# A new order of the work of one period in a software pipeline over sequences

**Profiler page.** One profiled execution on the slowest core, in us unless ns is written; L12 is line 12 of the kernel. 1 busy time (PEld: TensorE's weight loads), 2 busy tenths in 40 slices (PEclk: granted clock), 3 DMA queues, 4 the chain that ended last, 5 costly groups with the idle time before them and its releaser, 6 DMA issues. The chain is left out here.

```text
span 2182.8 us, 46586 instructions
## 1 busy us (share of the span) xinstructions
PE 1943.9 (89%) x15392; PEld 1667.0 (76%) x15392; DVE 1298.2 (59%) x4387; ACT 1147.0 (53%) x2638; POOL 800.7 (37%) x702
## 2 busy tenths in 40 slices
PE   3899589999989899998989999994799999999997
PEld 3896357767777777777777776773699999999997
DVE  4221548787787878778777878763344444444442
ACT  2553446565566556565666656541445445445452
POOL 4100113344443434343443434433144434444444
PEclk9999669999999999999999999996799999999999
DMA  9851300100101100010100010012678787787784
GB/s 240 177 122 38 80 8 21 32 28 24 32 27 30 29 28 27 27 30 26 33 27 28 28 31 28 24 32 66 169 188 187 176 193 184 177 195 179 181 194 90
DMA packets 211699, 187.41 MB, mean 86 GB/s; under 512 B 52532, under 2 KB 192792, under 8 KB 211544
## 3 DMA queue, kind: packets, MB, share of 16 engines
q1 hardware_dynamic: 179480, 157.11, 26.9%
q0 software_dynamic: 32112, 29.23, 8.9%
HBM read 140.31 MB, written 48.09 MB: 86 GB/s over the span
## 5 line engine op out<-in xcount | busy, mean ns | idle before, releaser
L1578 POOL DMA_INDIRECT out<-task_out,task_ids x159 | 268.3, 1687 | 388.5 <-DVE task_out L1511 326.7
L1131 POOL DMA_INDIRECT dispatched<-rows,dest x192 | 268.4, 1398 | 315.3 <-DVE rows L845 256.6
L1620 PE MATMUL psum<-task_w,task_hidden 128*128 128x192 f32 x1908 | 318.9, 326 | 0.5 <-DVE task_out L1509 0.5
L1620 PEld LDWEIGHTS psum<-task_w,task_hidden 128*128 128x128 f32 x1908 | 308.9, 190 | 0.8 <-issue 0.8
L1290 PE MATMUL psum<-back_t,w 96*128 96x273 f32 x1024 | 249.0, 396 | 0.0
L1290 PEld LDWEIGHTS psum<-back_t,w 96*128 96x128 f32 x1024 | 194.5, 191 | 49.2 <-issue 11.3
L1547 ACT ACTIVATE task_hidden<-psum,task_b 128x384 f32<-128x384 f32 x318 | 183.1, 580 | 80.9 <-PE psum L1609 79.7
L1537 ACT ACTIVATE task_w_hi<-task_w 128x768 fp32r<-128x768 f32 x106 | 83.8, 837 | 249.6 <-DMA task_b<-expert_b 249.6
L352 PE MATMUL psum<-w_class,pixels_t 128*128 128x192 f32 (+1 forms) x840 | 141.8, 335 | 11.9 <-DVE pixels_t L255 11.8
L742 DVE TENSOR_TENSOR scores<-psum,cst 91x546 f32<-91x546 f32 x192 | 129.6, 715 | 27.4 <-PE psum L1238 27.4
L1509 DVE TENSOR_TENSOR task_out<-psum,task_b 128x192 f32<-128x192 f32 x159 | 57.0, 358 | 146.8 <-PE psum L1620 146.8
(11 more groups left out here) (213 smaller groups left out, 4587.7 us busy)
## 6 DMA issues: line engine op xcount, KB each, us to landing
task_w<-in_ffn_w SPq DMA_DIRECT2D x53, 576.0 KB, 4.1
task_w<-in_ffn_w SPq DMA_DIRECT2D x53, 384.0 KB, 4.4
task_w<-in_ffn_w SPq DMA_DIRECT2D x106, 192.0 KB, 4.5
pixels<-in_x SPq DMA_DIRECT2D x28, 672.0 KB, 12.0
task_rows<-dispatched SPq DMA_DIRECT2D x53, 288.0 KB, 3.3
h<-tokens SPq DMA_DIRECT2D x34, 204.8 KB
h_again<-tokens SPq DMA_DIRECT2D x34, 204.8 KB
out<-h SPq DMA_DIRECT2D x32, 204.8 KB
```

The costliest lines, as they stand in the source:

```text
L1131: PO.indirect_dma_start(out=mem.xs, out_offset=bass.IndirectOffsetOnAxis(ap=di[:, t.lane, q, j:j + 1], axis=0), in_=row[:, t.lane, j, q, : ...
L1578: nc.gpsimd.indirect_dma_start(out=out, out_offset=bass.IndirectOffsetOnAxis(ap=ids[:, u % 4, q:q + 1], axis=0), in_=ys[:, p, q, :], in_of ...
L1620: last = MM(DOWN[q % 2][:, 0:D], hid[:, p, m, q * 128:(q + 1) * 128], w2[:, p, m, :], start=(m == 0), stop=(m == NM - 1))
```

**Timings so far.**

- median of 3 runs: 2187.82 us (2186.22 to 2189.41)
- the profiled execution: 2184.61 us, span 2182.8 us
- TensorE matmul busy: 1943.9 us (89%)
- VectorE busy: 1298.2 us (59%)
- ScalarE busy: 1147.0 us (53%)
- GpSimd busy: 800.7 us (37%)
- 500 to 700 us (sequences): of 200 us: TensorE 183.15, VectorE 153.17, ScalarE 121.20, GpSimd 81.06; granted clock 1.00

**Computes.**

```python
x = layernorm(h)                                  # first norm
x_norm = rmsnorm(x, ln_w)
latent = silu(x_norm @ w_comp)                    # 192 -> 128
q, k, v = split(latent @ w_qkv)                   # 12 heads of 16
q, k = rope(rmsnorm(q, qn_w)), rope(rmsnorm(k, kn_w))      # head norm, rotation
q_f, k_f = elu(q) + 1, elu(k) + 1                 # features
gate = clip(sigmoid(amp * cos(phase) * temperature) * 1.2 - 0.1, 0.05, 0.95)
# causal linear attention with gate and decay, then out = out_num / den
x = x + rmsnorm(out, memn_w) @ w_proj * silu(latent @ w_outgate)
xn = rmsnorm(x, ffn_ln_w)                         # second norm
h = h + x + silu(xn @ w1) * (xn @ w2) @ w3        # four blocks of 128 hidden columns
flat = layernorm(h)
logits = flat @ router_w.T                        # top 2 of 8, ranks of the tokens in each expert
```

**Patch.** The order of the work within a period changes on all engines, and the following with it:

- the ranks of a sequence's tokens, and the scatter of its rows, come one period later than its router (a fifth stage, `o`); the loop has one period more at the end
- the transposes for the second norm go to banks 4 and 5 behind the latent product, where they went to banks 2 and 3 before the front's transposes
- on VectorE the gate's argument comes behind all three features, and the gate itself behind the residual; the first norm's statistics (`norm_in`) move from the end of the period before into the period, behind the scores and the states
- ScalarE makes the squares of all three chunks before it copies them
- the fourth SiLU is computed as z(1 + tanh(z/2))/2, with one more VectorE instruction, and a SiLU of one column (`warm`) stands at the end of ScalarE's period
- on TensorE the states come behind the second scores.

```diff
 VectorE
             def period_begin(f_, a_, b_, t_, o_):
+                if a:
+                    a.scores(0)
                 if t:
                     t.norm_in()
                 if a:
-                    a.state()
-                    a.scores(0)
                     a.scores(1)
+                    a.state(0)
+                    a.state(1)
+                if f_:
+                    norm_in(f_)
                 if t:
                     t.norm_out()
                 if b:
                     b.project()
                 if a:
                     a.scores(2)
+                if o:
+                    o.places()
                 if t:
                     t.top()
             def period_end(f_, a_, b_, t_, o_):
...
-                if t:
-                    t.places()
                 if f:
                     f.head_norm(b)
-                    f.gate_argument(b)
-                    f.features(2)
+                    if b:
+                        b.hidden(2)
+                    for q in range(NCH):
+                        f.features(q)
                     if b:
                         b.hidden(3)
-                    f.gate()
+                    f.gate_argument()
...
-                if after:
-                    norm_in(after)
                 if b:
                     b.residual()
+                if f:
+                    f.gate()
...
                 def hidden(self, m):
                     self.wait(f_silu, m, 4)
+                    if m == 3:
+                        V.scalar_tensor_tensor(th[:, m, :], th[:, m, :], 1.0, bank[FB[m]][:, 0:L], ALU.add, ALU.mult).then_inc(f_half, 1)
+                        self.wait(f_half)
+                        V.scalar_tensor_tensor(hid[:, m, :], th[:, m, :], 0.5, bank[FB[m] + 1][:, 0:L], ALU.mult, ALU.mult).then_inc(f_d, 1)
+                        return
 ScalarE
+                def squares(self):
+                    for q in range(NCH):
+                        self.wait(qk_mm, q, NCH)
+                        A(qb[...], bank[QK[q]][0:CH, 0:NQK], ACT.Square).then_inc(qk_sq, 1)
...
                 if b:
                     b.sumsq(0, att[:, b.lane], att_done, att_ss)
-                    b.copy_t(at_t, at_a)
+                    b.copy_t(at_t, at_a, 2)
+                if a:
+                    a.sums(0)
                 if f:
                     f.norm_out(1, xn)
...
                 if f:
                     f.x_t()
+                if t:
+                    t.top()
+                if f:
                     f.latent()
-                    f.qk(0, 1, 2)
+                if b:
+                    b.copy_t(x2_t, x2_a, 4)
+                if f:
+                    f.squares()
+                    f.qk()
                     f.rest(0, 1, 2)
...
                 if b:
                     b.silu(3)
                 if f:
+                    f.qk_t(0, 1, 2)
                     f.gate()
-                    f.qk_t()
+                    A(warm[:, :], c("tokno", CH)[:, 0:1], ACT.Silu)
 GpSimd
                 if t:
                     rank(t)
+                if f:
+                    norm(f.n)
+                if t:
                     numbers(t)
...
-                if t:
-                    scatter(t)
+                if o:
+                    scatter(o)
                 if f:
                     values(f.n)
-                if after:
-                    norm(after.n)
 TensorE
                 if a:
-                    a.state(0)
-                    a.state(1)
                     a.scores(0)
...
                 if a:
                     a.scores(1)
+                    a.state(0)
+                    a.state(1)
                 if b:
                     b.project()
...
                 if a:
                     a.values(1)
+                if o:
+                    o.ranks()
                 if t:
                     t.logits()
                 if a:
                     a.values(2)
-                if b:
-                    b.norm2_t()
+                if f:
+                    f.x_t()
                 if a:
                     a.sums_t(0)
-                if f:
-                    if b:
-                        b.wait(x2_a)
-                    f.x_t()
-                if a:
                     a.sums_t(1)
                     a.sums_t(2)
                 if f:
                     f.latent()
-                if t:
-                    t.ranks()
+                if b:
+                    b.norm2_t()
                 if f:
-                    f.qk()
+                    f.qk(b)
```

More of the change, by code:

```diff
@@ L372, in sequences @@
 def sequences(nc, mem, I, out):
-    FIRST, LOOPS = 3, (B - 4) // 2
-    assert B % 2 == 0 and B >= 6
+    FIRST, LOOPS = 4, (B - 5) // 2
+    assert B >= 7
     SCALE_MEAN = float(D) ** -0.5
@@ L422, in sequences @@
         lg = sb("logits", [CH, NCH, E])
+        warm = sb("silu_table", [CH, 1])
         mx, mi = sb("top_logits", [CH, NCH, 8]), sb("top_experts", [CH, NCH, 8], u32)
@@ L465, in sequences @@
         row_copied = sem("row_copied")
+        place_step = sem("place_step")
         tok_step, rows_numbered = sem("token_step"), sem("rows_numbered")
@@ L491, in stages @@
                 seq = lambda d: Seq(i, m - d)
-                return seq(0), seq(1), seq(2), seq(3), seq(-1)
+                return seq(0), seq(1), seq(2), seq(3), seq(4)
             def at_edge(m):
                 given = lambda s, k: s if 0 <= m - k < B else None
-                return [given(s, k) for s, k in zip(stages(0, m), (0, 1, 2, 3, -1))]
+                return [given(s, k) for s, k in zip(stages(0, m), range(5))]
             for m in range(FIRST):
@@ L505, in periods @@
             end(*at_edge(FIRST + 2 * LOOPS))
-            for m in range(FIRST + 2 * LOOPS + 1, B + 3):
+            for m in range(FIRST + 2 * LOOPS + 1, B + 4):
                 begin(*at_edge(m))
@@ L526, in _, with period @@
             sp.dma_start(out[NTOK:NTOK + T, :].rearrange("(c p) d -> p c d", c=TC), pad_x[:, :, 0:D]).then_inc(st_pad, 16)
-            def period(f, a, b, t, after):
+            def period(f, a, b, t, o):
                 if b:
@@ L588, in norm_in @@
                 V.tensor_scalar(nm[:, :, :], mv[:, 0, :, 0].unsqueeze(1).to_broadcast([CH, 2, NCH]), -1.0, None, ALU.mult).then_inc(var_done, 1)
-            norm_in(Seq(0, 0))
             s(V.memset(pad_x[:, :, :], 0.0))
@@ L616, in _ @@
             dve.sem_inc(tables, 1)
-            FRONT, ATT, TAIL = 26, 4, 11
+            FRONT, ATT, TAIL, PLACES = 26, 4, 6, 5
             class Front:
@@ L631, in link, with gate_argument @@
                     dve.wait_ge(front_step, self.n * FRONT + self.k)
-                def gate_argument(self, k):
+                def gate_argument(self):
                     self.wait(rest_a, NCH - 1, NCH)
@@ L644, in gate_argument @@
                     self.link(cosine(6))
-                    self.link(cosine(5), meanwhile=lambda: self.features(0))
-                    self.link(cosine(4), meanwhile=lambda: k and k.hidden(2))
+                    self.link(cosine(5))
+                    self.link(cosine(4))
                     self.link(cosine(3))
-                    self.link(cosine(2), meanwhile=lambda: self.features(1))
+                    self.link(cosine(2))
                     self.link(cosine(1))
@@ L654, in rotate @@
                     o1, o2 = slice(half * 8, half * 8 + 8), slice(8 - half * 8, 16 - half * 8)
+                    self.wait(qk_copied, q, NCH)
                     V.tensor_tensor(o[:, :, :, o1], a[:, :, :, o2],
@@ L684, in head_norm @@
                     self.link(better(), meanwhile=lambda: self.times_cos(1))
-                    self.link(V.tensor_tensor(nt[:, :], rq[:, :], rq[:, :], ALU.mult), meanwhile=lambda: k and k.hidden(0))
+                    self.link(V.tensor_tensor(nt[:, :], rq[:, :], rq[:, :], ALU.mult), meanwhile=lambda: self.cos_plus_sin(0))
                     self.link(V.scalar_tensor_tensor(nt[:, :], nt[:, :], 9.0 / 64.0, ss[:, :], ALU.mult, ALU.mult),
-                              meanwhile=lambda: self.cos_plus_sin(0))
+                              meanwhile=lambda: k and k.hidden(0))
                     self.link(quadratic(), meanwhile=lambda: self.rotate(2, 0))
@@ L729, in link, with state @@
                     dve.wait_ge(att_step, self.n * ATT + self.k)
[L731 to L737, removed]
+                def state(self, k):
+                    self.wait(st_mm, k, 2)
+                    V.tensor_tensor(states[:, k, :, :, 0:VE],
+                                    bank[6 + k][:, 0:GR * 128].rearrange("p (g r e) -> p g r e", g=GR, r=4)[:, :, :, 0:VE],
+                                    c("headblock").rearrange("p (r e) -> p r e", r=4).unsqueeze(1).to_broadcast([128, GR, 4, VE]),
+                                    ALU.mult).then_inc(st_d, 1)
                 def scores(self, q):
@@ L787, in _, with __init__ @@
             class Tail:
-                TOP = 6
```

(105 more changed lines are left out.)

21 lines of the change are left out of this document (7 added, 14 removed).

**Predicted.** TensorE, running its own order nearly without a break, was taken to set the end. Per period 2.4 us gained less 1.9 charged gives 0.5, 16 us over 32, less some 3 for filling: 13 us, so 2175 us, range 2142 to 2202.

**Effect.** Slower: a run takes 2.9% more time than it did.

The new order is slower: 2262.74 us in the median of five runs (2229.94 to 2275.05) against 2187.82 us (2185.10 to 2190.03), a ratio of 1.0293 with a 95% interval of 1.0245 to 1.0341; the ratio leaves out the two longest of the five runs. The profiled execution is the fastest of them, 2229.94 us with a span of 2228.1 us. Its mean granted clock is 0.922 where the kernel before had 0.962, and that is the first thing to look at: the order of the work changed, and TensorE's clock changed with it.

What follows compares the result with a forecast made beforehand.

Steps and rivals of the forecast that it cites:

- The waits to be won: TensorE's waits for features, their copies and back_t: 2.2 us of 2.3 goes, plus 0.2 from earlier squares; 2.4 us gained.
- The Silu table load: On ScalarE, the fourth SiLU needs no table load of 1.28 us, since the load moves to the period's end.
- The charge for VectorE's stretch: VectorE, residual to gated projection: gate and first norm (2.22 us) enter a nearly full 8.31 us; 1.9 us a period charged.
- The waits for masked scores: TensorE's waits for scores, some 0.7 us a period, were to fill up in part and so lower the charge.
- The net gain: Per period, 2.4 us gained less 1.9 us charged: 0.5 us, or 16 us over 32 periods.
- The way to the other side: Longer VectorE stretch and later gate also delay state and values: 3 us lost a period against 2.4 gained, 2208 us; slower 0.23.
- a busier TensorE is held back: Experiments' rival 1: TensorE is busier than before and held back for that, so more work makes it worse; no chance given.
- the new waits cost the time by themselves: Experiments' rival 2: the clock is a side effect and TensorE's new waits cost the time; no chance given.

**Why the prediction was wrong.**

**The main cause of the slowdown is TensorE's clock.** The new order puts scores, transposes and scores, with 1.06 us of waits among them, into one stretch in front of the states' dense products, and out of that stretch, and a second one before the router's products, the granted clock falls from 1.00 to 0.50 in some periods: 13 times between 340 and 1480 us, 177 us in all. With three dead products put into the first stretch alone, which add work, the kernel took 2178.05 us, 0.9982 of the kernel before (interval 0.9965 to 0.9999), where the new order as it is takes 1.0293 of it; the granted clock rose from 0.922 to 0.964.

**The waits to be won, forecast at 2.4 us a period.** The prediction added up TensorE's waits for the features, their copies and the transposed rows, and took nearly all of them as won. Right: the wait for the features went from 22.4 to 3.5 us in 800 us, and the waits for the copies (16.5 and 9.6 us) are no longer among the five largest, so that some 2.1 us a period was won if they are put at nothing. The Silu table load was not saved but moved to the end of the period; no run separates its share.

**The charge for VectorE's stretch, forecast at 1.9 us.** The gate and the first norm were to lengthen VectorE's work between residual and gated projection, and so hold up TensorE. Too high. From the residual to the gated projection it grew from 8.31 to 9.44 us, by 1.13 us, though the gate and the first norm (2.22 us) went into it; part of them filled idle time there. TensorE's new waits in a period at full clock are 0.65 us for the projection and 0.33 us for the residual. The waits for masked scores, which were to fill up in part, stayed (14.7 and 15.2 us in 800 us).

**The net gain, forecast at 0.5 us a period.** At full clock it was 0.95 us, 37.02 us against 37.97: more than forecast, mainly because the charge was too high.

**The step that failed: every term of the sum was taken at full clock.** The prediction read waits and durations from a stretch in which the clock was 1.00 and carried them over to the new order; a change of the clock was put at nothing, without a reason. The clock then cost 69 us over 29 steady periods of the profiled run (39.39 us on average instead of 37.02), against 28 us gained and 4 us lost at the ends. The way to the other side that the prediction named, later states and values through a longer VectorE stretch, is not what happened: at full clock TensorE went from the second scores to the states without a wait.

**Which parts of the change do it.** On the kernel before, the states moved behind the second scores left the time as it was (ratio 1.0000, 0.9985 to 1.0014) with no fall of the clock. With the gate's three VectorE instructions also moved behind the residual, the ratio was 1.1057 (1.1012 to 1.1103), and all 19 falls from 340 to 1450 us came out of the same stretch. The waits in that stretch were 0.56 us a period with the states alone, 1.06 us in the new order, and 1.06 or 1.40 us, 1.25 on average, with states and gate. They do not order the kernels by themselves: behind 1.06 us the clock fell in 7 of 29 periods of the new order, in 10 of 13 with states and gate, and in none where the first norm was moved behind the projection. The gate alone on the kernel before was not tried.

**The rivals.** That a busier TensorE is held back is ruled out: dead products added to the first stretch raised the clock and shortened the time, and the experts' part runs at 1.00 with TensorE busy 100% of the time. That the new waits cost the time by themselves is ruled out by the shorter period at full clock, new waits included (37.02 us against 37.97).

**What stays open.** Why the clock falls behind a stretch in one period and not behind the same stretch, with the same waits, in the next is not shown; nor do the runs separate the narrow products from the transposes and the waits. The falls of the second stretch, six of 13 in the profiled run, vanish when dead products are put there, but the kernel is then still at 1.0311, since the falls of the first go on. Four of the six also went when only the first stretch was filled, so the two are not independent. What in the new order makes the clock fall at the second stretch was not isolated: with the first norm moved behind the projection a new wait of 4.1 us for ScalarE's copy covered it (2375.43 us). The profiled run of the new order is its fastest; for the others only the mean clock is known. It falls as the time rises, from 0.922 at 2229.94 us over 0.905 at 2262.74 us to 0.899 at 2275.05 us, which fits the same cause, but where in those runs it fell is not shown.

**What to carry to other kernels.**

Before summing waits, look at what the new order puts next to what on TensorE: here narrow products, transposes and short waits that came together cost more than their own time, because the clock fell behind them in some periods. So compare the granted clock of a changed kernel with that of the kernel before first; if it differs, separate the periods at full clock from the others before judging the order. A few dead dense products where TensorE waits are a cheap test of it: if more work makes the kernel faster and the granted clock rises with it, as here, waits and load alone do not explain the slowdown.

**What the runs showed that was not expected.**

- No wait of long duration was needed: in the new order no single wait of TensorE at the first stretch exceeded 0.50 us, and three of them added to 1.06 us; behind one such place, at 694 us, the clock then stayed at half for some 24 us, with TensorE busy nearly all of the time. In the kernel before, TensorE waited up to 1.5 us at once for the features, at a clock of 1.00.
- The loss was very uneven: with the states behind the second scores, moving the gate as well raised the waits in the stretch from 0.56 to 1.25 us a period on average, and the time went from 2182.14 to 2417.71 us, 236 us in all.
- Periods at full clock differ in turn, 36.50 and 37.56 us. The loop holds two periods, and once in two VectorE idles at `den` with nothing to release it. With dead products in the first stretch alone, the timeline of VectorE shows such a time; TensorE's wait for `att` behind it came 11 times in 21 periods, 9.5 us in all:

```profile
915.92 0.18 DVE L751 TENSOR_TENSOR den<-psum,den_limit 91x24 f32<-91x24 f32 x1 [3.61 <-issue]
```

The kernel before idles there too (43.6 us in 11 times, 500 to 1300 us). That the end of the loop's body falls there is read from the code, and was not tested.
